# Closing a two-layer graph network: the first chunk of a row as a rounded pair instead of float32, with GpSimd taking its difference

**Profile.** How to read it: one execution, slowest core, us unless ns; L and a number is a source line. 1 busy time by engine, 2 the same in 40 slices (tenths; PEclk the granted TensorE clock), 3 DMA queues, 4 the chain that set the end, 5 groups by cost and what they waited for, 6 DMA issues and landing times.

```text
span 1447.3 us, 16825 instructions
## 1 busy us (share of the span) xinstructions
PE 1439.5 (99%) x6454; PEld 1187.6 (82%) x6454; DVE 1053.3 (73%) x1034; ACT 871.5 (60%) x914; POOL 0.2 (0%) x4
## 2 busy tenths in 40 slices
PE   9999999999999999999999999999999999999998
PEld 7888888888888888888888888888888888888776
DVE  6888877777777777767666667667667567667886
ACT  6777766666565655555555555545555455556785
POOL 0000000000000000000000000000000000000000
PEclk9999999999999999999999999999999999999999
DMA  9999999898888888888888788888888888988994
GB/s 373 369 385 341 347 347 320 310 324 324 294 302 289 299 299 286 285 283 292 274 278 282 264 278 275 271 264 276 257 270 269 251 256 282 321 307 310 333 358 173
DMA packets 122479, 431.23 MB, mean 298 GB/s; under 512 B 13856, under 2 KB 14496, under 8 KB 122400
## 3 DMA queue, kind: packets, MB, share of 16 engines
q1 hardware_dynamic: 122112, 429.97, 86.3%
q10 hardware_dynamic: 288, 0.20, 0.0%
HBM read 425.92 MB, written 4.19 MB: 297 GB/s over the span
## 4 chain that ended last, share of the span: by engine, by line
PE 99%; DMA 0%; DVE 0%; ACT 0%; SPq 0%; issue 0%
PE one L585 16%; PE one L587 16%; PE one L589 16%; PE again L585 9%; PE again L589 9%; PE again L587 9%; PE two L587 7%; PE two L585 7%; PE two L589 7%; PE again L581 1%; PE small L607 1%; PE small L596 1%; DMA a_raw<-a_t 0%; PE one L616 0%; DVE a_lo L428 0%; DVE side L468 0%
## 5 line engine op out<-in xcount | busy, mean ns | idle before, releaser
L428 DVE TENSOR_TENSOR a_lo<-a_raw,a_hi 128x1024 fp32r<-128x1024 f32 x775 | 942.7, 1224 | 358.3 <-ACT a_hi L334 315.1
L334 ACT CAST a_hi<-a_raw 128x1024 fp32r<-128x1024 f32 x775 | 811.2, 1050 | 531.8 <-PE two L589 371.7
L585 PE MATMUL one<-a_hi,y_lo 128*128 128x512 f32 x1012 | 396.2, 392 | 0.4 <-DVE y_lo L438 0.4
L587 PE MATMUL one<-a_hi,y_hi 128*128 128x512 f32 x1012 | 393.9, 389 | 0.0
L589 PE MATMUL one<-a_lo,y_hi 128*128 128x512 f32 x1012 | 393.8, 389 | 0.0
L589 PEld LDWEIGHTS one<-a_lo,y_hi 128*128 128x128 f32 x1012 | 190.0, 188 | 39.6
L585 PEld LDWEIGHTS one<-a_hi,y_lo 128*128 128x128 f32 x1012 | 190.1, 188 | 39.2 <-DVE y_lo L438 0.6
L587 PEld LDWEIGHTS one<-a_hi,y_hi 128*128 128x128 f32 x1012 | 190.0, 188 | 38.3
L585 PE MATMUL again<-a_hi,z_lo 128*128 128x512 f32 x538 | 214.8, 399 | 0.1
L589 PE MATMUL again<-a_lo,z_hi 128*128 128x512 f32 x538 | 209.6, 390 | 0.0
L587 PE MATMUL again<-a_hi,z_hi 128*128 128x512 f32 x538 | 209.5, 389 | 0.0
(11 more groups left out here) (70 smaller groups left out, 309.3 us busy)
## 6 DMA issues: line engine op xcount, KB each, us to landing
a_raw<-a_t SPq DMA_DIRECT2D x787, 512.0 KB, 5.1
side<-x_t SPq DMA_DIRECT2D x16, 256.0 KB, 9.6
x_again<-x_t SPq DMA_DIRECT2D x16, 256.0 KB, 4.6
out<-side SPq DMA_DIRECT2D x15, 256.0 KB, 5.6
z_lo_place<-a_t SPq DMA_DIRECT2D x6, 512.0 KB, 7.1
y_hi_place<-a_t SPq DMA_DIRECT2D x3, 512.0 KB, 6.4
out<-side SPq DMA_DIRECT2D x1, 128.0 KB, 1.7
out<-side ACTq DMA_DIRECT2D x1, 128.0 KB, 2.0
```

Source lines behind the costliest of these rows:

```text
L334: nc.scalar.copy(hi(n), raw(n)).then_inc(a_hi_made, 1)
L428: nc.vector.tensor_tensor(lo(n), raw(n), hi(n), ALU.subtract).then_inc(a_lo_made, 1)
L585: nc.tensor.matmul(total(s), lo_of[:, c.kb, k], hi(n)[:, t, :], start=begins, stop=False, skip_group_check=goes_on)
L587: nc.tensor.matmul(total(s), hi_of[:, c.kb, k], hi(n)[:, t, :], start=False, stop=False, skip_group_check=goes_on)
```

**Old kernel.**

| what | value |
|---|---|
| median of three runs | 1448.78 us |
| profiled execution, its time / its span | 1449.11 us / 1447.3 us |
| TensorE busy | 1439.5 us, 99% |
| VectorE busy | 1053.3 us, 73% |
| ScalarE busy | 871.5 us, 60% |
| GpSimd busy | 0.2 us |
| chain that ended last | TensorE 99% |
| float32 matmuls of the closing (line 581) | 40 records of 592 ns, from 1353.4 to 1429.3 us |
| VectorE, one difference of a chunk | 1224 ns on the mean, 775 of them |
| ScalarE, one rounding of a chunk | 1050 ns on the mean, 775 of them |
| granted clock of TensorE | 0.999 of full speed |

**Computes.**

```python
h = relu(adj @ (x @ W1) + b1)
h = relu(adj @ (h @ W2) + b2)
y = x + h
out = (y - mean(y)) / sqrt(var(y) + 1e-5)
```

**Change tried.** No chunk of the closing is native any more. ScalarE rounds the first chunk of those ten rows as it does the others, in the same ring of four; the difference of these ten is taken by GpSimd, in a program of its own with its own semaphore `a_lo_by_pool`; all other differences stay with VectorE. `z_raw` and its copy on ScalarE go; the fillers before the first load use a tile `zeros`.

```diff
             self.chunks.append(Chunk(CLOSE, r, blocks - GROUP + i // CHUNKS, i % CHUNKS, [("close", r)], home,
-                                     i == 0 and home is None))
+                                     False))
...
             self.made[n] = split
+            if c.kind == CLOSE and n == self.at[c.row, 0]:
+                self.rest_by_pool[n] = len(self.rest_by_pool) + 1
+            else:
+                self.rest_made[n] = split - len(self.rest_by_pool)
...
-                if r == blocks - GROUP:
-                    nc.scalar.copy(z_raw[:, :], small[:, 0, :HALF * P]).then_inc(z_raw_made, 1)
                 nc.scalar.copy(z_hi[:, r, :], small[:, 0, :]).then_inc(z_hi_made, 1)
...
-                if plan.at[w, i] in plan.made:
+                if plan.at[w, i] in plan.rest_made:
                     rest_of_chunk(plan.at[w, i])
...
+        @block.gpsimd
+        def _(pool):
+            for n in plan.rest_by_pool:
+                pool.wait_ge(a_hi_made, plan.made[n])
+                nc.gpsimd.tensor_tensor(lo(n), raw(n), hi(n), ALU.subtract).then_inc(a_lo_by_pool, 1)
...
+                elif n in plan.rest_by_pool:
+                    pe.wait_ge(a_lo_by_pool, plan.rest_by_pool[n])
                 elif n in plan.made:
-                    pe.wait_ge(a_lo_made, plan.made[n])
+                    pe.wait_ge(a_lo_made, plan.rest_made[n])
...
-                            weights = h1 if c.kind == LAYER1 else z_raw
-                            last = nc.tensor.matmul(total(s), weights[:, k], raw(n)[:, t, :],
+                            last = nc.tensor.matmul(total(s), h1[:, k], raw(n)[:, t, :],
...
-            pe.wait_ge(z_raw_made, 1)
             for w, i in plan.order:
```

More of the change, by code:

```diff
@@ L128, in __init__ @@
         self.made, self.made_ahead, split = {}, {}, 0
+        self.rest_made, self.rest_ahead_made, self.rest_by_pool = {}, {}, {}
         for n, c in enumerate(self.chunks):
@@ L132, in __init__ @@
                 self.made_ahead[self.ahead_at[n].row] = split
+                self.rest_ahead_made[self.ahead_at[n].row] = split
             if c.kind == CLOSE and c.home:
@@ L185, in gnn_kernel @@
         h1 = sb("h1", [P, BLOCK])
-        z_raw = sb("z_raw", [P, HALF * P])
+        zeros = sb("zeros", [P, P])
         w1_sb = sb("w1_sb", [P, D])
@@ L209, in gnn_kernel @@
         y_summed, y_hi_made, y_lo_made = sem("y_summed"), sem("y_hi_made"), sem("y_lo_made")
-        h1_made, z_raw_made, y_raw_made = sem("h1_made"), sem("z_raw_made"), sem("y_raw_made")
+        h1_made, y_raw_made = sem("h1_made"), sem("y_raw_made")
+        a_lo_by_pool = sem("a_lo_by_pool")
         zeros_set, y_half_summed = sem("zeros_set"), sem("y_half_summed")
@@ L503, in invert @@
                     .then_inc(shift_made, 1)
-            nc.vector.memset(z_raw[:, :P], 0.0).then_inc(zeros_set, 1)
+            nc.vector.memset(zeros[:, :], 0.0).then_inc(zeros_set, 1)
             nc.vector.memset(eps[:, :], EPS).then_inc(eps_set, 1)
@@ L568, in sum_chunk @@
                     pe.wait_ge(landed(n), landings(n))
+                elif n in plan.rest_by_pool:
+                    pe.wait_ge(a_lo_by_pool, plan.rest_by_pool[n])
                 elif n in plan.made:
-                    pe.wait_ge(a_lo_made, plan.made[n])
+                    pe.wait_ge(a_lo_made, plan.rest_made[n])
                 elif c.row in plan.made_ahead:
-                    pe.wait_ge(a_lo_made, plan.made_ahead[c.row])
+                    pe.wait_ge(a_lo_made, plan.rest_ahead_made[c.row])
                 for t in range(HALF):
@@ L621, in _ @@
             for _ in range(FILLERS):
-                nc.tensor.matmul(two[:, :P], z_raw[:, :P], z_raw[:, :P], start=True, stop=True)
+                nc.tensor.matmul(two[:, :P], zeros[:, :], zeros[:, :], start=True, stop=True)
             pe.wait_ge(w1_in, 16)
```

**Predicted.** TensorE was taken to bound the closing; 3.2 us less float32 work alone would give 1445.6 us, but hold-ups in ten rows were to make it plus 3 to 6 us: 1452.5 us, range 1445.5 to 1460.

**After the run.** The kernel now needs 0.74% more time.

The changed kernel takes 1459.54 us (median of six runs, 1458.08 to 1460.67) against 1448.80 us before (six runs): 10.7 us longer, ratio 1.0074 (95% interval 1.0061 to 1.0087). Its profiled execution has a span of 1458.0 us against 1447.3.

A forecast was written before the change was run, and what follows sets the result against it.

The forecast's parts named there:

- contention of GpSimd with VectorE's subtractions: Closing, ten changed rows: VectorE instructions with two SBUF inputs contend with GpSimd's reads; plus 3 to 6 us; slower 0.61.
- The hold-up, taken as 1.2 us in a changed row: VectorE's two-input subtractions held up about 1.2 us of GpSimd's run, against 0.6 us of room; changed rows 0.3 longer than before.
- GpSimd's duration, taken as 2 to 3 us: GpSimd's difference in each changed row of the closing: 2 to 3 us, against VectorE's 1.2 us.
- late results of GpSimd may add to the loss: Changed rows of the closing: with late GpSimd results they last more than the 0.3 us longer than before.
- The removed float32 work, 3.2 us: TensorE in the closing: ten float32 chunks go, 0.32 us relieved each, 3.2 us in all; 1445.6 us if nothing else binds.
- ScalarE with nearly no room under four casts a row: Four closing rows, three changed: ScalarE rises from 20.59 to 23.4 us while TensorE needs 23.8.
- The rival of the forecast, GpSimd unhindered beside VectorE: Closing: GpSimd works unhindered within its 3 us, TensorE never waits, 1445.6 us; faster by over 0.2% had chance 0.17.

**Why the prediction was right, and where its size was off.**

**The main cause.** While GpSimd subtracts (2.39 us, once in each of ten rows), a VectorE subtraction beside it stands still: 18.0 us in ten rows, up to 2.2 us in one. A row of VectorE's work grows from 5.55 to as much as 7.77 us, past TensorE's row of about 6.2 us, and VectorE sets the pace of the closing. With GpSimd writing in place of reading the kernel took 1447.82 us against 1459.54; with a read by GpSimd that nobody needs added to the kernel before, that kernel rose from 1448.87 to 1455.67 us.

**That the kernel gets slower, through contention of GpSimd with VectorE's subtractions: right.** It was forecast with no row for it. The run in which GpSimd only writes and the one in which it reads beside the kernel before bear it out. The forecast time, 1452.5 us, was 7 us short of the measured 1459.54: a loss of 3.7 us forecast, 10.7 measured. That the range to 1460 still held it was luck in the size.

**The hold-up, taken as 1.2 us in a changed row: this is the term that was mis-sized.** It was about half of GpSimd's run, without a reason given for the half. Measured are 1.86 (3.08 against 1.22) to 2.2 us (3.43 against 1.22) in seven of the ten rows and 0.5 to 1.6 in the first three. The hold-up is total for as long as both want to run, and in those seven rows VectorE's subtraction begins within 0.5 us of GpSimd's. Four rows with three changed ones took 28.46 us, where the forecast's terms give 22.0 + 3 x 1.2 = 25.6; the loss over before (24.81) is 1.2 us a changed row, not 0.3. Ten such rows would make 12 us, and from the first row's ReLU and residual on VectorE (`add_x`) to that of the fourteenth the changed kernel does take 12.1 us longer (91.16 against 79.08). Of this 1.1 us comes back in the next row, which takes 4.19 us against 5.26: that leaves the 10.7, with 0.3 from an earlier start.

**GpSimd's duration, taken as 2 to 3 us: right,** 2.39 us. The Trainium skill, "GPSIMD Engine Reference", section "3. Performance versus the Vector engine", has GpSimd 1.96 times slower than VectorE in a float32 addition of two tensors; here, for subtractions of 128x1024, it is 2.39 against 1.22 us, 1.96 times.

**That late results of GpSimd may add to the loss: not so.** TensorE's weight loads waited for VectorE's differences nine times (12.8 us), and no wait names GpSimd's.

**The removed float32 work, 3.2 us, as the reward if nothing else binds, and ScalarE with nearly no room under four casts a row: both fit.** With GpSimd writing only, when VectorE is undisturbed, TensorE's busy time fell by 2.8 us, but the kernel took 1447.82 us and not the 1445.6 of the full reward, with ScalarE busy for 23.37 of 24.58 us in four rows. That ScalarE's casts take the rest is read from waits and wasn't tested alone.

**The rival of the forecast, GpSimd unhindered beside VectorE: wrong.** GpSimd kept within its 3 us in nine of ten rows, but VectorE's subtraction beside it took up to 3.43 us in place of 1.22. With VectorE doing all the work alone the kernel took 1452.73 us, less than with GpSimd's help.

**What to carry to other kernels.**

Handing work from VectorE to GpSimd relieves VectorE only while VectorE doesn't itself need two operands from the buffer memory: 2.39 us of GpSimd took the place of 1.14 us of VectorE and meanwhile stopped VectorE for up to 2.2. Before giving GpSimd a task that reads the buffer memory, lay its run on VectorE's timeline and count what it would cover: beside `add_x`, with one operand in PSUM, 0.6 us of the run cost nothing, while what covered a subtraction stopped it. And work taken from the bounding engine is worth only what the next one has room for: here about 1 of 3.2 us, within the noise of the runs, with VectorE left in peace.

**What the runs showed of the hardware.**

- The hold-up is of both sides and total, not a sharing: a held-up subtraction of VectorE ends 1.07 to 1.09 us after GpSimd, whenever it began; GpSimd takes 3.50 or 3.10 us in place of 2.40 when VectorE's subtraction was first. Either reads two operands from the buffer memory.
- The instruction that waits is shown as busy by the profile: VectorE's busy share is 98% in the four rows although over a fifth of it is standing still (2.2 us in each of two changed rows and 1.9 in the third, 6.3 of 27.92 us). Only its duration, 3.43 in place of 1.22 us, gives it away.
- A fill by GpSimd (0.95 us for 128x1024 float32) leaves VectorE's subtraction at 1.21 us, and GpSimd's subtraction leaves VectorE's `add_x`, with one operand in PSUM, at 0.68 us.
